# A selective-scan block on one Trainium2 core: 7 of 16 states get their increments from GpSimd and their decays in PSUM, and the input projections are spread over two places of every step

## The chip, the cores and the metric

The kernel runs on one core of a Trainium2 chip. The metric is the device time of one execution in microseconds; before the change the median of three runs is 1229.4 us (1225.34 to 1230.72). Engines are written as in the profile: PE (tensor engine), DVE (vector), ACT (scalar), POOL (GpSimd), SP (the queue that issues DMAs).

## The reference, cut to what matters

16 images and texts are embedded into 16 x 141 tokens of 192 features. A layer norm and a bidirectional Mamba block follow, then a router and a mixture of 8 experts (top 2). All of it is float32. The Mamba block, once per direction:

```python
xz = einsum('bld,ed->ble', x, in_w);  u, z = split(xz)       # 384 channels each
u  = silu(causal depthwise conv of width 4 over u)
dt, Bm, Cm = split(u @ xproj_w.T)                            # 12, 16, 16
delta = softplus(dt @ dt_w.T + dt_b)
h[t] = exp(delta[t]*A) * h[t-1] + delta[t]*Bm[t]*u[t]        # 16 states per channel
y[t] = sum_n h[t,n]*Cm[t,n] + u[t]*D
out  = (y * silu(z)) @ out_w.T                               # added to the residual
```

## The kernel before, in words

**Staging.** An item `it` is 4 batches in one direction (`it` = 2g+d, g = 0..3, d = 0, 1), so there are 8 items. An item has KI = 12 steps `k`; step k treats batch k//3 and 128 of the 384 channels (m = k%3). Channels lie on partitions; a step holds 16 states x 141 tokens = 2256 columns. While item `it` is scanned, the inputs of item it+1 are made: projections of u and z, convolution, x_dbl, dt, softplus. Every engine has its own instruction list in program order, and semaphores tie the lists together. Items 1 to 6 run inside or beside a loop over g; the last item makes no further inputs and interleaves layer norm and router instead.

**A step.** ACT writes 16 decays exp(delta*A) into `dA` (SBUF, two buffers), one instruction per state (`decay`, L502), for step k as soon as scan k-2 has ended. DVE runs `scan` (L1103: x = dA*x + inc over all 2256 columns), then `mult_b` for k+1 (L1090: inc = du*B into PSUM, inc has one buffer, so it follows the scan), then `mult_c` (L1110: the last 2 states times C). POOL multiplies the other 14 states by C (L1417). PE's `sum_states` (L757, L761, L764) adds D*u and the 16 states of step k-2 with 17 matmuls against diagonal or identity matrices into `py`, one PSUM bank that three steps fill. A float32 matmul is two PE instructions in the profile. DVE's `finish` (L1128) multiplies the full py by silu(z) at steps 4, 7 and 10 and, for the last batch, at step 1 of the next item; the first `sum_states` of the next batch waits for it. `X` (scan output) has three buffers: scan k waits for `sum_states` of k-3.

**Other work in the lists.** PE: `in_proj` (L677, 8 instructions for one of the 3 parts of u or z), `conv` (L710, 16 instructions), `xproj` (L720), `dt_proj` (L734), `out_proj` (L745, parts of 24 and 12 instructions) all write the same two banks `pg`, so each waits until its predecessor there has been read: by ACT's copies `copy_u`, `copy_conv`, `copy_dt`, `copy_z`, or by DVE's `add_out` (L1137). ACT also runs Silu, Abs, Exp and Ln over 1692 columns with a table load at every change of set. DVE runs `softplus_add` (L1115) and `softplus_mult` (L1121) and a third of the convolution (L1071). SP's `load_chunk` (L323) broadcasts B and C rows of one batch, two DMAs of 1128 KB into one of two slots, as soon as the batch two before is used up.

Of the kernel before, what the change touches and what calls it, by code (L numbers as in the profile page):

```python
# [34 lines left out]
MD = DI // 128  # L35
# [4 lines left out]
CM = 14  # L40
CM_LAST = 6
# [4 lines left out]
CP = 2  # L46
KI = GB * MD
CW = NS * L
PADL = L + 6
# [33 lines left out]
def fusion_kernel(nc, a, out):  # L83
    ctx = ExitStack()
    with ctx:  # L85
# [26 lines left out]
        diag_conv = sb("diag_conv", [128, CP, 4, 128])  # L112
# [9 lines left out]
        dA = dAf.rearrange("p (s n) -> p s n", s=2)  # L122
# [67 lines left out]
        inc = px[:, 0:5, :].rearrange("p a n -> p (a n)")[:, 0:CW]  # L190
# [25 lines left out]
        zero_col = sem("zero_col")  # L216
# [19 lines left out]
        PARTS = ((0, 80), (80, TP))  # L236

# [24 lines left out]
        def by_pool(it, k, last):  # L262

            return CM_LAST if last and k == KI - 1 else CM

# [7 lines left out]
        def _(sp):  # L273
# [36 lines left out]
            def load_chunk(g, d, b):  # L310
                it, s = 2 * g + d, b % 2
                need(sp, dbu_d, KI * it + MD * (b - 2) + MD)
                apart(sp)
                need(sp, hc_vec, KI * it + MD * (b - 2) + MD)
# [67 lines left out]
            sp.wait_ge(hc_vec, KI * (2 * NG - 1) + 3 * MD)  # L382
# [22 lines left out]
        def _(act):  # L405
# [9 lines left out]
            def copy_u(it, m, src=pg):  # L415

                act.wait_ge(u_mm, MD * it + m + 1)
                if m < CP:
                    need(act, conv_mm, CP * (it - 1) + m + 1)
                else:  # L420
                    need(act, conv_d, it)
# [3 lines left out]
            def first_tap(it, s, d):  # L425

                m, o = CP, 0 if d == 0 else 6
                need(act, du_d, it - 1)
                need(act, dA_rdy, KI * (it - 1))
                act.wait_ge(u_cp, MD * (it + 1))  # L430
                nc.scalar.activation(delta[:, s, m, :].rearrange("p (b t) -> p b t", b=GB), upad[:, m, :, o:o + L], ACT.Identity,
                                     bias=chan[:, d, 0, m:m + 1], scale=conv_w[:, d, m, 0:1]).then_inc(tap_act, 1)

            def conv_taps(it, d):

                need(act, conv_mm, CP * it)
                for m in range(CP):
                    for k in range(4):
                        last = nc.scalar.activation(diag_conv[:, m, k, :], ident[:, :], ACT.Copy, scale=conv_w[:, d, m, k:k + 1])
                last.then_inc(taps_rdy, 1)  # L440

            def copy_conv(it, s, d, m, src=pg):

                act.wait_ge(conv_mm, CP * it + m + 1)
                nc.scalar.activation(halves(delta[:, s, m, :]), src[:, :, 0:HG], ACT.Identity, bias=chan[:, d, 0, m:m + 1]).then_inc(c_cp, 1)

            def silu_u(it, s):

                act.wait_ge(c_cp, CP * (it + 1))
                act.wait_ge(conv_d, it + 1)  # L450
# [42 lines left out]
            def decay(it, s, d, k):  # L493
# [5 lines left out]
                rows = dA[:, k % 2, :].rearrange("p (n t) -> p n t", n=NS)  # L499
                t0, t1 = (1, L) if d == 0 else (0, L - 1)  # L500
                for n in range(NS):
                    last = nc.scalar.activation(rows[:, n, t0:t1], delta[:, s, m, b * L + t0:b * L + t1], ACT.Exp,  # L502
                                                scale=negA[:, d, m, n:n + 1])
                last.then_inc(dA_rdy, 1)

            def early_steps(it, k, e):

                if k == 0:
                    copy_u(it + 1, 0)
                    conv_taps(it + 1, e)  # L510
                if k == 1:
                    copy_u(it + 1, 1)
                    copy_u(it + 1, 2)
                    first_tap(it + 1, e, e)
# [5 lines left out]
            def late_steps(it, k, e):  # L520

                if k == 5:
                    silu_u(it + 1, e)
                if k == 6:
                    copy_dbl(it + 1)
                if k == 7:
                    copy_dt(it + 1, e, e, 0)
                    copy_dt(it + 1, e, e, 1)
                if k == 8:
                    copy_dt(it + 1, e, e, 2)  # L530
                    softplus_exp(it + 1, e)
                if k == 9:
                    softplus_ln(it + 1, e)
                    copy_z(it + 1, e, 0)
                if k == 10:
                    copy_z(it + 1, e, 1)
                if k == 11:
                    copy_z(it + 1, e, 2)
# [14 lines left out]
            def group(g, last):  # L553
                for d in range(2):
# [3 lines left out]
                    for k in range(KI):  # L558
                        decay(it, d, d, k)
# [3 lines left out]
                        early_steps(it, k, e)  # L563
                        if begins(it) and k == 4:
                            silu_z(0, 0)
                        late_steps(it, k, e)
# [23 lines left out]
            conv_taps(0, 0)  # L590
# [7 lines left out]
            first_tap(0, 0, 0)  # L598
            copy_conv(0, 0, 0, 0, pair[1])
            copy_conv(0, 0, 0, 1, pair[0])  # L600
            silu_u(0, 0)
# [41 lines left out]
        def _(pe):  # L643
# [38 lines left out]
            def proj_u(g, d, m):  # L682
                it = 2 * g + d
                if m == 0:
                    pe.wait_ge(z_cp, MD * it)
                else:
                    pe.wait_ge(u_cp, MD * it + m)
# [10 lines left out]
            def conv(it, d, m, dst=pg):  # L698

                if m == 0:  # L700
                    pe.wait_ge(taps_rdy, it + 1)
                    pe.wait_ge(u_cp, MD * it + (2 if begins(it) else 3))
                elif begins(it):
                    pe.wait_ge(u_cp, 3)
                else:
                    pe.wait_ge(c_cp, CP * it + m)
                for half in range(2):
                    for k in range(4):
                        o = k if d == 0 else 6 - k
                        last = nc.tensor.matmul(dst[:, half, 0:HG], diag_conv[:, m, k, :],  # L710
# [39 lines left out]
            def sum_states(it, d, k, last=False):  # L750

                b, m = k // MD, k % MD
                cm = by_pool(it, k, last)
# [5 lines left out]
                pe.wait_ge(hc_vec, KI * it + k + 1)  # L759
                for n in range(cm, NS):  # L760
                    nc.tensor.matmul(dst, ident[:, :], X[:, k % 3, n * L:(n + 1) * L], start=False, stop=False, skip_group_check=True)  # L761
                pe.wait_ge(hc_pool, KI * it + k + 1)
                for n in range(cm):
                    end = nc.tensor.matmul(dst, ident[:, :], X[:, k % 3, n * L:(n + 1) * L],  # L764
                                           start=False, stop=(n == cm - 1), skip_group_check=True)
# [41 lines left out]
            def early_inputs(it, n, e, k, late, prev):  # L807

                if k == 0 and not late:
                    proj_u(*n, 0)  # L810
                if k == 0 and late:
                    proj_u(*n, 1)
                if k == 1 and late:
                    proj_u(*n, 2)
                if k in (1, 2) and late:
                    conv(it + 1, e, k - 1)
                if prev and k == 3 and late:
                    pe.wait_ge(c_cp, CP * (it + 2))
                    out_proj(it - 1, e, 0)
                if prev and k == 4 and late:  # L820
                    pe.wait_ge(h_add, 2 * it - 1)
                    out_proj(it - 1, e, 1)

            def late_inputs(n, k, late):

                if k == 5 and late:
                    xproj(*n)
                if k == 6 and late:
                    dt_proj(*n, 0)
                if k == 7 and not late:  # L830
                    dt_proj(*n, 1)
# [651 lines left out]
```

## Time and profile before

| what | value |
|---|---|
| median of 3 runs | 1229.4 us |
| profiled execution | 1224.97 us, span 1222.9 us |
| PE busy | 1014.3 us (83%) |
| DVE busy | 1021.6 us (84%) |
| ACT busy | 779.6 us (64%) |
| POOL busy | 565.0 us (46%) |
| HBM read | 96.01 MB |

The span falls into a prologue (to about 91 us), the scan stage of 8 items (to about 935 us) and the router and expert stage (to the end). Inside the scan stage one item takes about 103 us. "Busy" is per engine; matmul ends are modelled; PEclk is the clock granted to the tensor engine as a share of 2.4 GHz.

### The profile page before, as it was taken

How to read it: one execution, taken by the hardware profiler on the slowest of the kernel's cores; microseconds unless marked ns; L12 is line 12 of the kernel's file. 1: busy time of each engine (PE TensorE's matmuls, PEld its weight loads, DVE VectorE, ACT ScalarE, POOL GpSimd, SP SyncE). 2: the span in 40 equal slices, each digit the busy share in tenths (PEclk: the TensorE clock that was granted, in tenths of full speed). 3: DMA queues.
4: the chain of work that ended last, by engine and by line, in shares of the span. 5: the costliest groups of instructions: out<-in, count | busy, mean ns of one | idle time of the engine just before them, and what ended most of it. 6: DMA issues, size and time to landing. Idle time of an engine off the chain costs nothing. (4 is left out here: it accounts for less than half of the span.)

```text
span 1222.9 us, 18513 instructions
## 1 busy us (share of the span) xinstructions
PE 1014.3 (83%) x6422; PEld 915.5 (75%) x6422; DVE 1021.6 (84%) x1024; ACT 779.6 (64%) x2092; POOL 565.0 (46%) x192
## 2 busy tenths in 40 slices
PE   3978779898897979788897798965899449999997
PEld 2856668777776867787786787855788339999996
DVE  2668999999999999999999999899975665665563
ACT  0377998798869869787977986875461103333332
POOL 1003555455445454545545545444542056666664
PEclk8967899999988999999899899887888659999999
DMA  8240332223322223222233222330341912223232
GB/s 196 62 158 1 108 123 77 76 83 108 116 79 76 77 84 137 88 76 79 77 99 131 76 77 76 104 117 31 128 127 31 290 36 41 40 39 42 43 40 26
DMA packets 40454, 106.21 MB, mean 87 GB/s; under 512 B 10413, under 2 KB 27583, under 8 KB 32190
## 3 DMA queue, kind: packets, MB, share of 16 engines
q1 hardware_dynamic: 30718, 95.60, 24.3%
q0 software_dynamic: 9520, 9.61, 5.5%
q8 instruction: 42, 0.69, 0.2%
q14 instruction: 30, 0.25, 0.1%
q10 hardware_dynamic: 144, 0.07, 0.0%
HBM read 96.01 MB, written 8.44 MB: 85 GB/s over the span
## 5 line engine op out<-in xcount | busy, mean ns | idle before, releaser
L1417 POOL TENSOR_TENSOR work<-work 128x1974 f32<-128x1974 f32 x96 | 417.6, 4351 | 511.4 <-DVE work L1110 511.4
L502 ACT ACTIVATE work<-acts,negA 128x140 f32<-128x140 f32 x1536 | 474.0, 399 | 31.9 <-DVE work L1103 31.7
L1103 DVE TENSOR_TENSOR_SCAN work<-work,px 128x2256 f32<-128x2256 f32 x96 | 465.2, 4846 | 13.9 <-ACT work L502 11.7
L764 PE MATMUL px<-work,ident 128*128 128x141 f32 x2672 | 372.2, 300 | 6.1 <-POOL work L1417 6.0
L764 PEld LDWEIGHTS px<-work,ident 128*128 128x128 f32 x2672 | 364.2, 206 | 8.5 <-POOL work L1417 8.0
L1090 DVE TENSOR_TENSOR px<-acts,work 128x2256 f32<-128x2256 f32 x96 | 241.0, 2511 | 2.9
L677 PE MATMUL pg<-xT,work 96*128 (+1 forms) x360 | 105.8, 441 | 25.8 <-ACT acts L459 14.7
L1401 POOL DMA_INDIRECT out<-acts,xp_w x43 | 88.5, 2058 | 75.4 <-DMA out<-acts,xp_w 65.1
L677 PEld LDWEIGHTS pg<-xT,work 96*128 96x128 f32 x360 | 70.7, 206 | 46.9 <-issue 30.8
L757 PE MATMUL px<-acts,diagD 128*128 128x141 f32 x192 | 49.0, 341 | 68.0 <-DVE acts L1128 68.0
L631 ACT ACTIVATE acts<-pg,acts 128x128 f32<-128x128 f32 x132 | 38.9, 365 | 103.1 <-PE pg L954 103.1
L757 PEld LDWEIGHTS px<-acts,diagD 128*128 128x128 f32 x192 | 36.8, 215 | 87.2 <-DVE acts L1128 76.1
L945 PE MATMUL px<-acts 128*128 128x192 f32 x516 | 93.0, 330 | 0.0
L945 PEld LDWEIGHTS px<-acts 128*128 128x128 f32 x516 | 81.7, 190 | 3.2 <-ACT acts L631 0.3
L631 ACT ACTIVATE acts<-px,acts 128x128 f32<-128x128 f32 x126 | 37.1, 365 | 65.8 <-PE px L954 65.8
L761 PE MATMUL px<-work,ident 128*128 128x141 f32 x400 | 76.0, 321 | 0.0
L1321 DVE COPY acts<-work 96x1536 f32 x43 | 41.1, 956 | 39.8 <-DVE acts L1346 38.5
L710 PE MATMUL pg<-upad,diag_conv 128*128 128x282 f32 x240 | 62.2, 412 | 5.4 <-ACT upad L422 5.4
L761 PEld LDWEIGHTS px<-work,ident 128*128 128x128 f32 x400 | 66.2, 224 | 0.0
L954 PE MATMUL pg<-acts 96*128 96x128 f32 x528 | 65.2, 282 | 0.5 <-DVE acts L1337 0.5
L954 PEld LDWEIGHTS pg<-acts 96*128 96x128 f32 x528 | 64.2, 198 | 0.9 <-DVE acts L1337 0.9
L710 PEld LDWEIGHTS pg<-upad,diag_conv 128*128 128x128 f32 x240 | 45.6, 194 | 20.0 <-ACT upad L422 4.7
(165 smaller groups left out, 1097.0 us busy)
## 6 DMA issues: line engine op xcount, KB each, us to landing
work<-bc_rows SPq DMA_DIRECT2D x64, 1128.0 KB, 8.4
work<-in_W2b SPq DMA_DIRECT2D x8, 579.0 KB, 10.3
work<-in_W1T SPq DMA_DIRECT2D x8, 576.0 KB, 9.7
work<-in_patches SPq DMA_DIRECT2D x1, 2304.0 KB, 23.2
out<-h SPq DMA_DIRECT2D x1, 1440.0 KB
normalised<-acts SPq DMA_DIRECT2D x2, 480.0 KB
work<-in_patches SPq DMA_DIRECT2D x1, 768.0 KB, 8.0
work<-in_b SPq DMA_DIRECT2D x8, 96.0 KB, 11.0
```

Of the source, the lines that this page charges most:

```text
L502: last = nc.scalar.activation(rows[:, n, t0:t1], delta[:, s, m, b * L + t0:b * L + t1], ACT.Exp, scale=negA[:, d, m, n:n + 1])
L677: last = nc.tensor.matmul(dst[:, half, 0:HG], in_w[0:KD, d, c, 128 * m:128 * (m + 1)], xT[0:KD, c, bass.ds(g * GT + half * HG, HG)], start ...
L710: last = nc.tensor.matmul(dst[:, half, 0:HG], diag_conv[:, m, k, :], upad[:, m, 2 * half:2 * half + 2, o:o + L], start=(k == 0), stop=(k = ...
L757: nc.tensor.matmul(dst, diagD[:, d, m, :], us[:, d, m, b * L:(b + 1) * L], start=(m == 0), stop=False, skip_group_check=True)
L761: nc.tensor.matmul(dst, ident[:, :], X[:, k % 3, n * L:(n + 1) * L], start=False, stop=False, skip_group_check=True)
L764: end = nc.tensor.matmul(dst, ident[:, :], X[:, k % 3, n * L:(n + 1) * L], start=False, stop=(n == cm - 1), skip_group_check=True)
L945: last = nc.tensor.matmul(px[:, 2 + s % 2, 0:D], mid[:, s % 2, f, :], w2[s % 2][:, D * f:D * (f + 1)], start=(f == 0), stop=(f == FM - 1))
L954: last = nc.tensor.matmul(pair[s % 2][:, 2 * f // FM, ST * (f % (FM // 2)):ST * (f % (FM // 2) + 1)], w1[s % 2][0:KD, c, 128 * f:128 * (f ...
L1090: nc.vector.tensor_tensor(by_state(inc), du[:, s, m, b * L:(b + 1) * L].unsqueeze(1).to_broadcast([128, NS, L]), by_state(bc[:, b % 2, 0, ...
L1103: nc.vector.tensor_tensor_scan(x, dec, add, 0.0, ALU.mult, ALU.add).then_inc(scan_d, 1)
L1401: pool.indirect_dma_start(out, bass.IndirectOffsetOnAxis(to_now[:, s:s + 1], 0), ye[:, s], None, compute_op=ALU.add).then_inc(ye_st[s], 16)
L1417: nc.gpsimd.tensor_tensor(x, x, bc[:, b % 2, 1, 0:o], ALU.mult).then_inc(hc_pool, 1)
```

## The change

- The states are divided: NP = 7 "pool states" and 9 "own states". Per step the scan is two DVE instructions. For the pool states the decays lie in PSUM (`dA_p`, one buffer, written by ACT's `psum_decays` after the previous pool scan), the increments in SBUF (`inc_p`, two buffers, written by POOL's new `mult_b`). For the own states the decays stay in SBUF and the increments in PSUM.
- DVE's `mult_b` covers 9 states and reads du from a copy in PSUM (`copy_drive`). POOL does the C multiplication of all 16 states in two instructions (DVE takes the 9 own states only in the very last step), so POOL has three instructions per step, DVE has no `mult_c`.
- All three parts of the convolution run on PE; DVE's taps and ACT's `first_tap` go; each part has its own `conv_taps`.
- PE does input work ahead of and behind each `sum_states`; ACT makes its copies between the own and the PSUM decays or after both. `add_out` moves to the start of step 0 and, in step 2, between `copy_drive` and the own scan. Projection 0 of u waits for that first `add_out`.
- `softplus_add` moves from step 9 to the end of step 8.

```diff
-CM = 14
-CM_LAST = 6
-CP = 2
+CP = MD
+NP = 7
+PW = NP * L
+DW = CW - PW
...
-        inc = px[:, 0:5, :].rearrange("p a n -> p (a n)")[:, 0:CW]
+        inc = px[:, 0:3, :].rearrange("p a n -> p (a n)")[:, 0:DW]
+        drive = px[:, 2, DW - 2 * 512:DW - 2 * 512 + L]
+        dA_p = px[:, 3:5, :].rearrange("p a n -> p (a n)")[:, 0:PW]
...
+            def psum_decays(it, s, d, k):            # ACT
...
+                if k == 0:
+                    act.wait_ge(zero_col, 2 * it + 1)
+                else:
+                    act.wait_ge(scan_p, KI * it + k)
+                rows = by_state(dA_p)
+                for n in range(NP):
+                    last = nc.scalar.activation(rows[:, n, t0:t1], step, ACT.Exp, scale=negA[:, d, m, n:n + 1])
+                last.then_inc(dAp_rdy, 1)
...
+            def between_decays(it, k, e):
+                if k == 1:
+                    copy_u(it + 1, 0)
+                if k == 2:
+                    copy_u(it + 1, 2)
+                if k == 4:
+                    copy_conv(it + 1, e, e, 2)
+                if k == 6:
+                    copy_dt(it + 1, e, e, 0)
+                if k == 7:
+                    copy_dt(it + 1, e, e, 2)
+                if k == 8:
+                    copy_z(it + 1, e, 0)
+                if k == 9:
+                    copy_z(it + 1, e, 1)
+            def after_decays(it, k, e):
+                if k < 2:
+                    if k == 1:
+                        copy_u(it + 1, 1)
+                    conv_taps(it + 1, e, k)
+                if k == 2:
+                    copy_conv(it + 1, e, e, 0)
+                    conv_taps(it + 1, e, 2)
+                if k == 3:
+                    copy_conv(it + 1, e, e, 1)
+                if k == 4:
+                    silu_u(it + 1, e)
+                if k == 5:
+                    copy_dbl(it + 1)
+                if k == 6:
+                    copy_dt(it + 1, e, e, 1)
+                if k == 7:
+                    softplus_exp(it + 1, e)
+                if k == 8:
+                    softplus_ln(it + 1, e)
+                if k == 9:
+                    copy_z(it + 1, e, 2)
+                if k == 11:
+                    silu_z(it + 1, e)
...
+            def inputs_ahead(it, n, e, k, prev):     # PE, before sum_states(k - 2)
+                if prev and k == 0:
+                    pe.wait_ge(z_cp, MD * (it + 1))
                     out_proj(it - 1, e, 0)
+                if k == 1:
+                    proj_u(*n, 1, prev)
+                if k in (2, 3):
+                    conv(it + 1, e, k - 2, prev=prev)
+                if k == 5:
+                    xproj(*n)
+                if k == 6:
+                    dt_proj(*n, 1)
+                if k == 9:
+                    proj_z(*n, 2)
+            def inputs_behind(it, n, e, k, prev):    # PE, after it
+                if k in (0, 1):
+                    proj_u(*n, 2 * k, prev)
+                if prev and k == 2:
+                    pe.wait_ge(c_cp, CP * (it + 1) + 1)
                     out_proj(it - 1, e, 1)
+                if k == 3:
+                    conv(it + 1, e, 2)
+                if k in (5, 6):
+                    dt_proj(*n, 2 * (k - 5))
+                if k in (7, 8):
+                    proj_z(*n, k - 7)
...
                     for k in range(KI):              # DVE
-                        scan(it, d, k)
+                        if prev and more and k == 0:
+                            add_out(g - 1 if d == 0 else g, it - 1, 0)
+                        scan_pool_states(it, d, k)
+                        if k + 1 < KI:
+                            copy_drive(it, d, k + 1)
+                        elif more:
+                            copy_drive(it + 1, e, 0)
+                        if prev and more and k == 2:
+                            add_out(g - 1 if d == 0 else g, it - 1, 1)
+                        scan_own_states(it, d, k)
...
-                        if more and k == 2:
-                            conv(it + 1, e, e)
-                        if prev and more and k == 3:
-                            add_out(g - 1 if d == 0 else g, it - 1, 0)
-                        if more and k == 9:
-                            softplus_mult(it + 1, e)
-                        mult_c(it, k, not more)
+                        if more and k == 8:
+                            softplus_add(it + 1, e)
+                        if final(k, not more):
+                            mult_c(it, k)
...
+                    for k in range(KI):              # POOL
+                        pool.wait_ge(scan_p, KI * it + k + 1)
+                        mult_c(k, slice(0, PW)).then_inc(hc_p, 1)
+                        if k + 2 < KI:
+                            mult_b(it, d, k + 2)
+                        elif more:
+                            mult_b(it + 1, 1 - d, k + 2 - KI)
+                        if not final(k, not more):
+                            pool.wait_ge(scan_d, KI * it + k + 1)
+                            mult_c(k, slice(PW, CW)).then_inc(hc_pool, 1)
```

## Rows read from the trace of the kernel before

**Rows 1.** Page, first part: busy us (share of the span) and instructions by engine.
```profile
PE 1014.3 (83%) x6422; PEld 915.5 (75%) x6422; DVE 1021.6 (84%) x1024; ACT 779.6 (64%) x2092; POOL 565.0 (46%) x192
```

**Rows 2.** Timeline of DVE, item 3 into 4: start us, us, instruction.
```profile
405.23 0.07 DVE L1080 MEMSET work<- 128x16 f32 x1
...
434.66 0.94 DVE L1137 TENSOR_TENSOR h<-h,pg 94x768 f32 x1
...
448.68 0.53 DVE L1137 TENSOR_TENSOR h<-h,pg 94x384 f32 x1
...
451.90 4.85 DVE L1103 TENSOR_TENSOR_SCAN work<-work,px 128x2256 f32<-128x2256 f32 x1
456.78 2.52 DVE L1090 TENSOR_TENSOR px<-acts,work 128x2256 f32<-128x2256 f32 x1
...
481.68 1.90 DVE L1115 SCALAR_TENSOR_TENSOR acts<-acts 128x1692 f32<-128x1692 f32 x1
...
492.86 0.57 DVE L1128 TENSOR_TENSOR acts<-px,acts 128x423 f32<-128x423 f32 x1
...
508.68 0.07 DVE L1080 MEMSET work<- 128x16 f32 x1
```

**Rows 3.** Groups by line and shape: busy us, mean ns, idle before and releaser.
```profile
L1103 DVE TENSOR_TENSOR_SCAN work<-work,px 128x2256 f32<-128x2256 f32 x96 | 465.2, 4846 | 13.9 <-ACT work L502 11.7 <-PE px L764 2.2
L1417 POOL TENSOR_TENSOR work<-work 128x1974 f32<-128x1974 f32 x95 | 415.7, 4376 | 509.4 <-DVE work L1110 509.4
L1090 DVE TENSOR_TENSOR px<-acts,work 128x2256 f32<-128x2256 f32 x96 | 241.0, 2511 | 2.9
L1110 DVE TENSOR_TENSOR work<-work 128x282 f32<-128x282 f32 x95 | 42.2, 444 | 0.0
L1417 POOL TENSOR_TENSOR work<-work 128x846 f32<-128x846 f32 x1 | 2.0, 1973 | 2.1 <-DVE work L1110 2.1
```

**Rows 4.** Timeline of PE in the same item.
```profile
408.70 2.06 PE L677 MATMUL pg<-xT,work 96*128 x8
411.49 4.08 PE L710 MATMUL pg<-upad,diag_conv 128*128 128x282 f32 x16 [0.73 <-ACT upad L422]
...
419.51 3.97 PE L710 MATMUL pg<-upad,diag_conv 128*128 128x282 f32 x16
423.31 0.40 PE L757 MATMUL px<-acts,diagD 128*128 128x141 f32 x2
...
427.42 4.06 PE L745 MATMUL pg<-out_w,acts 128*94 128x192 f32 x24
...
435.65 2.19 PE L745 MATMUL pg<-out_w,acts 128*94 128x192 f32 x12
...
493.49 0.51 PE L757 MATMUL px<-acts,diagD 128*128 128x141 f32 x2 [4.17 <-DVE acts L1128]
...
494.54 4.98 PE L764 MATMUL px<-work,ident 128*128 128x141 f32 x28
```

**Rows 5.** Busy time by stretch: length, PE, PEld, DVE, ACT, POOL, PEclk, DMA share, GB/s.
```profile
493.50:500.00 6.50, 6.02 (x34) 5.80 (x34) 6.50 (x3) 6.47 (x17) 3.71 (x1) 0.74 0.01 4
```

**Rows 6.** Timeline of ACT in the same item.
```profile
442.17 4.94 ACT L502 ACTIVATE work<-acts,negA 128x140 f32<-128x140 f32 x16
...
467.79 1.62 ACT L484 ACTIVATE acts<-acts 128x1692 f32<-128x1692 f32 x1
...
475.92 1.28 ACT L491 ACT_TABLE_LOAD   x1
```

**Rows 7.** Timeline of DVE behind the router.
```profile
978.27 1.75 DVE L1293 TENSOR_TENSOR xT<-acts,upad 94x1536 bf16<-94x1536 bf16 x1
979.94 2.40 DVE L1295 TENSOR_TENSOR acts<-acts,upad 94x516 bf16<-94x516 bf16 x1
```

**Rows 8.** Timeline of POOL in the same stretch.
```profile
978.43 3.35 POOL L247 TENSOR_TENSOR acts<-acts 94x1032 bf16<-94x1032 bf16 x1 [43.35 <-DVE acts L1295]
```

**Rows 9.** Line L323 (loads of B and C) from 100 to 820 us.
```profile
DMA to landing us min/median/max: 6.2/7.6/10.1
```

More of the change, by code:

```diff
@@ L260, in score_cols, with final @@
             return pg[0:TP, n // 4, 2 * D + 3 * NE * (n % 4):2 * D + 3 * NE * (n % 4 + 1)]
-        def by_pool(it, k, last):
-            return CM_LAST if last and k == KI - 1 else CM
+        def final(k, last):
+            return last and k == KI - 1
         def of_batch(x, b):
@@ L417, in copy_u, with conv_taps @@
                 act.wait_ge(u_mm, MD * it + m + 1)
[L418 to L421, printed above, removed]
+                need(act, conv_mm, CP * (it - 1) + m + 1)
                 nc.scalar.activation(upad[:, m, :, 3:3 + L].rearrange("p (a b) t -> p a b t", a=2),
                                      src[:, :, 0:HG].rearrange("p a (b t) -> p a b t", b=2), ACT.Copy).then_inc(u_cp, 1)
[L425 to L439, printed above, removed]
+            def conv_taps(it, d, m):
+                need(act, conv_mm, CP * (it - 1) + m + 1 if m < 2 else CP * it + m - 1)
+                if CP > 2 and m == 0:
+                    need(act, conv_mm, CP * it)
+                for k in range(4):
+                    last = nc.scalar.activation(diag_conv[:, m % 2, k, :], ident[:, :], ACT.Copy, scale=conv_w[:, d, m, k:k + 1])
                 last.then_inc(taps_rdy, 1)
@@ L498, in decay @@
                 need(act, scan_d, KI * it + k - 1)
-                rows = dA[:, k % 2, :].rearrange("p (n t) -> p n t", n=NS)
                 t0, t1 = (1, L) if d == 0 else (0, L - 1)
-                for n in range(NS):
-                    last = nc.scalar.activation(rows[:, n, t0:t1], delta[:, s, m, b * L + t0:b * L + t1], ACT.Exp,
-                                                scale=negA[:, d, m, n:n + 1])
+                step = delta[:, s, m, b * L + t0:b * L + t1]
+                rows = by_state(dA[:, k % 2, :])
@@ L504, in decay @@
+                for n in range(NP, NS):
+                    last = nc.scalar.activation(rows[:, n - NP, t0:t1], step, ACT.Exp, scale=negA[:, d, m, n:n + 1])
                 last.then_inc(dA_rdy, 1)
-            def early_steps(it, k, e):
+            def psum_decays(it, s, d, k):
+                b, m = k // MD, k % MD
+                t0, t1 = (1, L) if d == 0 else (0, L - 1)
+                step = delta[:, s, m, b * L + t0:b * L + t1]
                 if k == 0:
+                    act.wait_ge(zero_col, 2 * it + 1)
[5 more added lines that the diff above has]
+                last.then_inc(dAp_rdy, 1)
@@ L558, in group @@
                     for k in range(KI):
[L559 removed]
+                        own_decays(it, d, d, k)
+                        if more:
+                            between_decays(it, k, e)
+                        psum_decays(it, d, d, k)
                         if not more:
@@ L758, in sum_states @@
                                  start=(m == 0), stop=False, skip_group_check=True)
[L759 to L763, printed above, removed]
+                pe.wait_ge(hc_p, KI * it + k + 1)
+                for n in range(NS):
+                    if n == NP and final(k, last):
+                        pe.wait_ge(hc_vec, 1)
+                    elif n == NP:
+                        pe.wait_ge(hc_pool, KI * it + k + 1)
                     end = nc.tensor.matmul(dst, ident[:, :], X[:, k % 3, n * L:(n + 1) * L],
-                                           start=False, stop=(n == cm - 1), skip_group_check=True)
+                                           start=False, stop=(n == NS - 1), skip_group_check=True)
                 end.then_inc(y_mm, 1)
@@ L1086, in mult_b @@
                     dve.wait_ge(du_d, it + 1)
+                need(dve, dbu_d, KI * it + k)
+                nc.vector.tensor_copy(drive, du[:, s, m, b * L:(b + 1) * L]).then_inc(drive_cp, 1)
+            def mult_b(it, s, k):
+                b, m = k // MD, k % MD
+                dve.wait_ge(drive_cp, KI * it + k + 1)
                 if m == 0:
@@ L1157, in group @@
                             finish(it, d, (k - 4) // MD)
-                        if prev and more and k == 5:
-                            add_out(g - 1 if d == 0 else g, it - 1, 1)
                         if not more and k in (3, 4):
```

170 lines of the change are left out of this document (70 added, 100 removed).

## The prediction, made before the changed kernel ran

> **What bounds the kernel now.** I read the page first: DVE and PE are both above 80% busy, ACT follows, POOL works under half of the time [rows 1]. The timeline of DVE says how this splits by stage. Between the two small memsets that follow the first scan of an item lie 508.68 - 405.23 = 103.45 us, the period of one item [rows 2]; there are 8 items in a span of 1222.9 us. Within an ordinary step DVE starts a scan, 4.88 us later the B multiplication, and then the C multiplication [rows 2]. With the group means 4.846, 2.511 and 0.444 us [rows 3], and about 0.1 us of overlap at hand-overs where nothing is awaited, a step is 7.7 us; 12 steps are 92 us, and finish, add_out, softplus and convolution taps make up most of the rest. DVE's scan waited only 13.9 us in 96 steps and its B multiplication 2.9 us [rows 3]: the scan stage is bound by DVE. POOL is idle for 509 us before its multiplication, always waiting for DVE [rows 3]: that is the reserve which the change spends. PE has little reserve: one `sum_states` takes 427.42 - 423.31 = 4.11 us [rows 4], 49 us of an item before any projection.
>
> **The change, engine by engine.** DVE. The scan of 2256 columns becomes 987 + 1269. At 4.846 us for 2256 and a start-up of 0.15 us (what the two multiplications of rows 3 leave: (2511 - 444)/(2256 - 282) = 1.047 ns per column, 149 ns fixed) these are 2.20 and 2.79 us. The B multiplication over 1269 columns is 0.149 + 1.33 = 1.48 us. The drive copy of 141 columns is not in the trace; it lies between nothing and the 0.44 us of the 282-column row [rows 3]; 0.30 us by the same line. A step is then 6.55 us instead of 7.7. Taps (2.4 us an item) go as well. Alone, DVE would need some 86 us an item.
>
> POOL. From 4376 and 1973 ns for 1974 and 846 columns [rows 3] follow 2.13 ns per column and 0.17 us fixed: 2.27 + 2.27 + 2.87 = 7.4 us a step, 89 us an item. This is more than DVE needs but less than the period of today, so POOL does not bind at 103 us.
>
> ACT. 16 decays are 4.94 us [rows 6] and stay. A third copy of a convolution result (about 0.7 us) and four diagonals more replace the first tap: about +1 us. Decays to PSUM are nowhere in the trace; the nearest row is 4.94/16 = 0.31 us each to SBUF [rows 6]. Above, I allow that row plus 0.05 us, below, minus 0.05 us, 0.35 us a step either way, and take the row. The Trainium skill (ScalarE: Activation LUTs, the pipeline for one element) says PSUM is ScalarE's lower-latency destination, which gives no number here and leans to the lower bound.
>
> PE. One more convolution part: 423.31 - 419.51 = 3.80 us an item [rows 4].
>
> **The order, which decides.** PE's single result area pg and the single bank py make a serial chain. After own scan 10, finish must empty py before sum_states 9 may start; today PE waits 4.17 us there [rows 4]. From then on PE runs, in the new order: sum 9, out_proj part 0, sum 10, u0, [ACT copy] u1, sum 11, u2, [ACT copy] conv 0, sum 0, out_proj part 1, conv 1, sum 1, conv 2. Today the same list runs beside DVE, since nothing on DVE waits for its end: the adds come at steps 3 and 5 and Silu at step 5. After the change two links pull it onto DVE's path. The add of part 1 stands ahead of own scan 2, so DVE stops at step 2 until PE has got there. The copy of convolution part 2 stands ahead of the PSUM decays of step 4, and pool scan 4 needs these. The length of the chain, from the end of own scan 10 to the start of pool scan 4:
>
> - finish 0.57 [rows 2]; five sums at 4.11 = 20.55; out_proj part 0: 431.3 - 427.4, 3.9;
> - u0 and u2 with their copies 411.49 - 408.70 = 2.79 each, u1 1.9: 7.5 [rows 4]; conv 0 and 1 at 3.80, conv 2 to its end 3.97: 11.6 [rows 4];
> - out_proj part 1 to its end 2.19 [rows 4], the add 0.53 [rows 2], hand-overs 0.1: 2.8, for conv 1 waits for that add;
> - copy 0.7, seven decays 7/16 of 4.94 = 2.16: 2.9;
> - the first sum after the wait ran 494.54 + 4.98 - 493.49 = 6.0 us [rows 4] at a granted clock of 0.74 [rows 5]: 1.9 more, as PE will again have waited.
>
> Sum 51.7 us, in which DVE has only five and a half steps, some 38 us. From pool scan 4 to the end of own scan 10, ACT is the longer one at three places:
>
> - 4 to 5: Silu between two table loads, 1.28 + 1.62 + 1.28, and 16 decays 4.94 [rows 6]: 9.1;
> - 5 to 6 and 6 to 7: DVE steps 6.55 each: 13.1;
> - 7 to 8: Abs and Exp 3.2, 4.94, one copy 0.6: 8.7;
> - 8 to 9: Ln with two loads 4.2, 4.94, one copy 0.6: 9.7;
> - 9 to 10: a DVE step, softplus_mult 1.83 (483.5 - 481.68 for its twin of the same size [rows 2]), and a wait for the lock below, 1.0: 9.4;
> - own scan 10 ends 5.2 after pool scan 10 starts.
>
> Sum 55.2; the item takes 106.9 us, against 103.45 now: +3.4.
>
> **The lock.** Today POOL works only under the scan, and no DVE instruction with two SBUF inputs meets it. Behind the router two do: POOL's multiplication issued at 978.43 ends at 981.78, 1.76 us after DVE's earlier one at 980.02, and DVE's next, of 516 columns, takes 2.40 us, ending 0.56 us after POOL's [rows 7, 8]. Each waits out the other. The Trainium skill (SBUF, Who interferes with whom) has the same rule, an exclusive lock for a whole instruction when DVE has two SBUF inputs and GpSimd reads; by it the scans and multiplications of the change, one operand of each in PSUM, never meet it, and the trace agrees. What is left are the two softplus instructions of an item, each 0 to 2.9 us of waiting (POOL's longest); one lies on the path, 1.0 taken.
>
> **Transfers.** Today a B/C slot has two steps for its load. Now POOL asks for the new rows one step and one instruction after it frees the slot, 7.4 + 2.3 = 9.7 us. Landing takes 7.6, at most 10.1 us [rows 9], and the second of two DMAs is issued half a microsecond later. It just fits, and POOL has slack of 14 us an item, so I cost it at nothing; were POOL bound, up to 1 us per load and 4 an item.
>
> **The sum.** Items 1 to 6 have the whole chain: 6 x 3.4 = +20. Item 0 has no out_proj of a predecessor: about -1.5. The last item has neither inputs nor an early add; it gains about 3 us at its start and 1.1 us a step until the router's chain on PE takes over at step 5, less lock waits of its 18 normalisations: -8. The prologue has the third convolution in line: +3.8. Together +14 on 1225.0 (span 1222.9 and 2.1 around it) = 1239; on the median 1229.4, which is 4.4 higher, 1243. I take 1241.
>
> **Rivals.** *The slow terms fall out.* PE keeps its full clock (-1.9), no lock wait (-1.0), decays to PSUM 0.05 shorter in the ACT-bound steps (-1.2): 102.8, or down to 101.5 with shorter copies; times 6 to 7, and the -6 of the ends: 1205 to 1225. For it: each term comes from one row. Chance 0.22. *The chain does not bind.* If PE were ahead of the two links, POOL would set the pace: 12 x 7.4 + two lock waits of 1.9 = 93 us, 7 x 10 less, with the ends some 1154 us. Against it: the list above is 43 us of matmuls alone that can't start before finish 10. It decides if S(4) minus own scan 10 falls under 40 us. Chance 0.12. The skill's advice (GPSIMD Engine Reference, Performance versus the Vector engine) to leave elementwise work on DVE would speak against even that. *DVE pays for PSUM on both sides.* The B multiplication reads and writes PSUM; no row has this. If it ran at half rate, +1.3 us in the four DVE-bound steps, or if both softplus waits were 2.9: 110 to 113 us, 1260 to 1290. Chance 0.13. *Loads come late*, at 1 to 2 us each once POOL is the bound: 1250 to 1290, chance 0.10. My forecast, 1226 to 1257, has 0.43.
>
> **Chances and range.** What can be told from no change is about 0.5%, 6 us: 1223 to 1236. Faster: 0.12, 0.14 of the first rival and 0.01 of my own: 0.27. Same: 0.08 and 0.12, 0.20. Slower: 0.31, 0.12 and 0.10: 0.53. The range leaves out the fast rival and the upper end of the slow ones: 1200 to 1275.
>
> **What would show it.** Item period 105 to 108 us; DVE busy some 84 us of it, its idle time ahead of the add of step 2 (released by PE) and ahead of pool scans 4, 5, 8 and 9 (released by ACT); PE without a gap from sum 9 to conv 2; POOL busy about 89 us an item and never the releaser of DVE; instructions of 2.2, 2.8, 1.5 and 0.3 us on DVE. I am wrong if DVE reaches the add of step 2 later than PE, or if the period is under 100 us.

## The result: 5.0% slower

The changed kernel takes 1288.8 us (median of 4 runs, 1287.9 to 1290.5) against 1227.4 us: a ratio of 1.050, 95% interval 1.047 to 1.054. Forecast were 1241 us and 1200 to 1275. The sign was right and so was the place of the first part; the size was not: +61 us instead of +14.

The first part of the page shows what was moved; it answers to [rows 1]:

```profile
PE 1053.1 (82%) x6550; PEld 944.5 (73%) x6550; DVE 932.3 (72%) x1105; ACT 786.6 (61%) x2124; POOL 843.5 (66%) x383
```

DVE has 89 us less to do and POOL 278 us more, and yet the span grew from 1222.9 to 1286.8 us. For the seven items that have a successor, one stretch of the windows view (from the memset after the first scan of item 0 to that of item 7; columns as in [rows 5]) of the kernel before and then of the changed kernel:

```profile
95.81:818.08 722.27, 612.53 (x3758) 543.00 (x3759) 702.00 (x342) 599.39 (x1573) 367.58 (x84) 0.93 0.26 88
```

```profile
99.55:881.56 782.01, 653.69 (x3901) 573.81 (x3900) 624.35 (x413) 604.53 (x1600) 614.27 (x253) 0.90 0.24 82
```

An item takes 782.0/7 = 111.7 us instead of 103.2, and no engine fills it: PE is busy 93.4 us of it, DVE 89.2, POOL 87.8, ACT 86.4. Before, DVE was busy 100.3 of 103.2. So the bound is no engine now but the order in which they wait for each other. What DVE waits for in the scan stage, by the view of waits (total us, times, longest):

```profile
DVE work L1118 <- ACT px L509: 101.7, 42, 5.2
DVE h L1166 <- PE pg L767: 50.1, 12, 5.7
```

L509 is `psum_decays`, L1166 `add_out`. POOL does not appear. The prediction put waits at the add of step 2 and ahead of pool scans 4, 5, 8 and 9. They stand at the first four; pool scan 9 does not wait, and pool scans 1, 2 and 7 and the add of step 0 wait too. From the timeline of DVE, one item (comparable to [rows 2]):

```profile
414.13 2.78 DVE L1118 TENSOR_TENSOR_SCAN work<-work,px 128x1269 f32<-128x1269 f32 x1
...
453.41 0.55 DVE L1166 TENSOR_TENSOR h<-h,pg 94x384 f32 x1 [5.73 <-PE pg L767]
...
469.03 2.21 DVE L1118 TENSOR_TENSOR_SCAN work<-px,work 128x987 f32<-128x987 f32 x1 [4.15 <-ACT px L509]
...
478.18 2.21 DVE L1118 TENSOR_TENSOR_SCAN work<-px,work 128x987 f32<-128x987 f32 x1 [2.16 <-ACT px L509]
...
484.79 2.20 DVE L1118 TENSOR_TENSOR_SCAN work<-px,work 128x987 f32<-128x987 f32 x1
...
494.92 2.21 DVE L1118 TENSOR_TENSOR_SCAN work<-px,work 128x987 f32<-128x987 f32 x1 [3.44 <-ACT px L509]
...
503.43 2.21 DVE L1118 TENSOR_TENSOR_SCAN work<-px,work 128x987 f32<-128x987 f32 x1 [1.52 <-ACT px L509]
...
510.06 4.58 DVE L1144 SCALAR_TENSOR_TENSOR acts<-acts 128x1692 f32<-128x1692 f32 x1
514.56 2.20 DVE L1118 TENSOR_TENSOR_SCAN work<-px,work 128x987 f32<-128x987 f32 x1
...
519.58 3.37 DVE L1150 TENSOR_TENSOR acts<-acts 128x1692 f32<-128x1692 f32 x1
...
524.26 2.20 DVE L1118 TENSOR_TENSOR_SCAN work<-px,work 128x987 f32<-128x987 f32 x1
```

Pool scans 4 to 10 start at 469.03, 478.18, 484.79, 494.92, 503.43, 514.56 and 524.26. Against the forecast:

| stretch | forecast | this item | all items |
|---|---|---|---|
| end of own scan 10 to pool scan 4 | 51.7 | 52.1 | 52.0 to 54.3 |
| 4 to 5 (Silu) | 9.1 | 9.15 | 9.1 to 9.2 |
| 5 to 6 | 6.55 | 6.6 | 6.6 |
| **6 to 7 (dt)** | **6.55** | **10.1** | 8.4 to 10.1 |
| 7 to 8 (Abs, Exp) | 8.7 | 8.5 | 8.5 |
| **8 to 9 (Ln, softplus_add)** | **9.7** | **11.1** | 11.1 |
| 9 to 10 (softplus_mult) | 9.4 | 9.7 | 9.7 |
| pool scan 10 to the end of own scan 10 | 5.2 | 5.1 | 5.1 |
| item | 106.9 | 112.4 | 110.3 to 114.7 |

The two bold rows make 5.0 us in this item. Step 6 to 7 takes 10.1 us in four of the seven items and 8.4 to 8.5 in the other three. Why it is long, in the timeline of PE:

```profile
481.99 1.91 PE L756 MATMUL pg<-dbl,dt_w 12*128 12x282 f32 x4 [1.62 <-ACT acts L470]
483.83 0.84 PE L778 MATMUL px<-acts,diagD 128*128 128x141 f32 x2
484.46 6.33 PE L786 MATMUL px<-work,ident 128*128 128x141 f32 x32
490.73 1.22 PE L756 MATMUL pg<-dbl,dt_w 12*128 12x282 f32 x4
```

and of ACT:

```profile
491.98 0.73 ACT L470 ACTIVATE acts<-pg,chan 128x564 f32<-128x564 f32 x1 [4.59 <-PE pg L756]
```

PE does dt part 1, a sum, dt part 2; ACT's copy of part 2 waits 4.6 us for it and stands ahead of the PSUM decays of step 7. It is the third link of the kind that the prediction found twice. The sum runs 6.9 us instead of 4.1, at a lowered clock; windows view, the sum's stretch:

```profile
483.80:490.70 6.90, 6.90 (x35) 6.76 (x34) 6.80 (x5) 3.59 (x11) 6.90 (x4) 0.61 0.28 72
```

0.61 of 2.4 GHz is a mix of the two levels, 1.2 and 2.4 GHz. In the 7.3 us up to 479.1 the clock had been 1.00; then come dt part 0, a gap of 1.6 us and dt part 1, which itself takes 1.91 us instead of 1.21. In the three shorter items the gap is the same, dt part 1 takes 1.2 to 1.5 us and the sum 5.7 to 6.0.

So the link and the clock act together. The sum's 2.8 us and the 0.7 of dt part 1 are 3.5 us, and step 6 to 7 is 3.55 us over its forecast. At the full clock the link costs next to nothing: in two items of the kernel of experiment 2, where the copy stands at the same place and the clock stayed at 1.00, the sum took 4.2 us and step 6 to 7 6.8 us.

Over the seven items the clock went from 0.93 to 0.90 (third column from the right in the two windows rows further up).

The other lengthened stretch is the lock, by which DVE and POOL wait out each other's instructions [rows 7, 8]. DVE's softplus_add takes 4.58 us instead of 1.90 [rows 2], softplus_mult 3.37. The timeline of POOL shows what they met:

```profile
509.98 2.88 POOL L1457 TENSOR_TENSOR work<-work 128x1269 f32<-128x1269 f32 x1
...
519.09 2.08 POOL L1451 TENSOR_TENSOR work<-acts,work 128x987 f32<-128x987 f32 x1
521.13 4.55 POOL L1457 TENSOR_TENSOR work<-work 128x1269 f32<-128x1269 f32 x1
```

DVE's add, issued at 510.06, sat out POOL's instruction to 512.86 and then ran 1.8 us. At 519.58 its multiplication waited for the POOL instruction that ends at 521.17, and POOL's next, issued at 521.13, was held in turn: 4.55 us for 2.88 us of work.

### The profile page after: what moved, and what is told of

The parts are those of the page before. It is cut to its first block and busy times, and to the rows that moved or that the text cites. A ratio compares the mean times of both kernels' runs of the same rounds, so it can differ in the third digit from the quotient of the medians.

```text
span 1286.8 us, 19235 instructions
## 1 busy us (share of the span) xinstructions
PE 1053.1 (82%) x6550; PEld 944.5 (73%) x6550; DVE 932.3 (72%) x1105; ACT 786.6 (61%) x2124; POOL 843.5 (66%) x383
## 5 line engine op out<-in xcount | busy, mean ns | idle before, releaser
L1457 POOL TENSOR_TENSOR work<-work 128x987 f32<-128x987 f32 (+1 forms) x191 | 503.4, 2639 | 205.7 <-DVE work L1118 205.6
L786 PE MATMUL px<-work,ident 128*128 128x141 f32 x3072 | 425.9, 300 | 0.0
L1118 DVE TENSOR_TENSOR_SCAN work<-px,work 128x987 f32<-128x987 f32 x96 | 211.8, 2207 | 114.5 <-ACT px L509 110.8
L495 ACT ACTIVATE work<-acts,negA 128x140 f32<-128x140 f32 x864 | 270.9, 400 | 1.7 <-DVE work L1118 1.4
L1118 DVE TENSOR_TENSOR_SCAN work<-work,px 128x1269 f32<-128x1269 f32 x96 | 267.1, 2782 | 0.0
L1451 POOL TENSOR_TENSOR work<-acts,work 128x987 f32<-128x987 f32 x96 | 202.2, 2107 | 84.1 <-DVE acts L1150 84.1
L509 ACT ACTIVATE px<-acts,negA 128x140 f32<-128x140 f32 x672 | 209.2, 365 | 39.8 <-DVE work L1118 35.4
L1111 DVE TENSOR_TENSOR px<-px,work 128x1269 f32<-128x1269 f32 x96 | 142.3, 1483 | 5.4
L649 ACT ACTIVATE acts<-pg,acts 128x128 f32<-128x128 f32 x132 | 38.8, 365 | 102.8 <-PE pg L978 102.8
L732 PE MATMUL pg<-upad,diag_conv 128*128 128x282 f32 x352 | 90.9, 411 | 10.3 <-ACT upad L422 5.6
L732 PEld LDWEIGHTS pg<-upad,diag_conv 128*128 128x128 f32 x352 | 66.3, 193 | 31.7 <-issue 8.4
## 6 DMA issues: line engine op xcount, KB each, us to landing
work<-in_W1T SPq DMA_DIRECT2D x8, 576.0 KB, 10.1
```

The lines of the kernel that those rows point to most:

```text
L495: last = nc.scalar.activation(rows[:, n - NP, t0:t1], step, ACT.Exp, scale=negA[:, d, m, n:n + 1])
L509: last = nc.scalar.activation(rows[:, n, t0:t1], step, ACT.Exp, scale=negA[:, d, m, n:n + 1])
L732: last = nc.tensor.matmul(dst[:, half, 0:HG], diag_conv[:, m % 2, k, :], upad[:, m, 2 * half:2 * half + 2, o:o + L], start=(k == 0), stop= ...
L1111: nc.vector.tensor_tensor(by_state(inc), drive.unsqueeze(1).to_broadcast([128, NS - NP, L]), by_state(bc[:, b % 2, 0, PW:]), ALU.mult).the ...
L1118: return nc.vector.tensor_tensor_scan(x, dec, add, 0.0, ALU.mult, ALU.add)
L1451: nc.gpsimd.tensor_tensor(by_state(inc_p[:, k % 2, :]), du[:, s, m, b * L:(b + 1) * L].unsqueeze(1).to_broadcast([128, NP, L]), by_state(b ...
```

## The experiments

The medians are of 4 runs each (10 where named); the kernel before ran 1224.5 to 1227.4 beside them. "Item" is the stretch between the same memsets over seven items, divided by seven; in the changed kernel 111.7 us. It is of the profiled execution, and so are the stretches in the table behind experiment 8, which splits the seven items of each kernel.

**1. The add of step 2.**

```diff
-                        if prev and more and k == 2:
-                            add_out(g - 1 if d == 0 else g, it - 1, 1)
                         scan_own_states(it, d, k)
+                        if prev and more and k == 2:
+                            add_out(g - 1 if d == 0 else g, it - 1, 1)
```

> Base is the changed kernel (1288.8 us). The add of out_proj part 1 stands behind own scan 2 instead of ahead of it. Chain theory (PE's list from finish 2 of the last item to convolution part 2 sets when pool scan 4 can start): DVE does its own scan of 2.8 us while it would wait, so the wait ahead of the add falls from 5.7 to about 2.9 us, the wait ahead of pool scan 4 grows from 4.2 to about 7 us, the item stays at 112.4 us and the time within 3 us of 1288.8. Rival (the wait at the add is itself the cost): 2.8 us an item over six items, about 1272 us.

Measured 1289.6 us, item 111.8. The waits of DVE, to be held against those above:

```profile
DVE work L1118 <- ACT px L509: 119.6, 42, 7.1
DVE h L1166 <- PE pg L767: 34.2, 12, 4.3
```

16 us left the one row and 18 came to the other; the longest wait for the PSUM decays is now 7.1 us. The largest single wait of DVE in an item was worth nothing: the theory held. What binds in this stretch is PE's list.

**2. The copy of convolution part 2.**

```diff
-                if k == 4:                       # between_decays
-                    copy_conv(it + 1, e, e, 2)
...
                 if k == 4:                       # after_decays
+                    copy_conv(it + 1, e, e, 2)
                     silu_u(it + 1, e)
```

> Base is the changed kernel. ACT's copy of convolution part 2 stands behind the PSUM decays of step 4, just ahead of Silu. Chain theory: Silu still needs the copy, and only the 2.2 us of PSUM decays leave the path between the copy and Silu: 7 items x 2.1, about 1274 us; the wait ahead of pool scan 4 is gone and one of similar size stands ahead of pool scan 5. Rival (the wait ahead of pool scan 4, 4.2 us, is all there is): 7 x 4.2 gone, about 1260 us.

Measured 1270.2 us, item 109.3: 18.6 us less, where theory said 15 and the rival 29. In the same item as above pool scan 4 starts without waiting and pool scan 5 waits 3.9 us. Up to pool scan 5 the seven items got 12.2 us shorter, 1.7 an item: removing a wait of 4.15 us brought somewhat less than the 2.2 us of decays that lay in line. Another 4.9 us came in step 6 to 7, where the clock fell less over the seven items.

**3. The copy of dt part 2.** The same edit with `copy_dt(it + 1, e, e, 2)` at k == 7, to ahead of `softplus_exp`.

> Base is the changed kernel. ACT's copy of dt part 2 stands behind the PSUM decays of step 7, just ahead of Abs and Exp. Theory: dt_proj 1, the sum at a lowered clock and dt_proj 2 are a serial chain of PE and ACT that ends in Abs; only the 2.2 us of PSUM decays leave the path: 7 x 2.1, about 1274 us. Rival (the 3.4 us wait ahead of pool scan 7 goes whole): 7 x 3.4, about 1265 us. If the dt chain were not on the path: no change.

Measured 1270.3 us, item 109.4, between the theory's 1274 and the first rival's 1265. The trace sides with that rival: step 6 to 7 takes 6.6 us in all seven items, so the whole excess of 19.7 us is gone from it, and the stretch up to pool scan 4 grew by 3.3 us in all. The dt chain is on the path; it was missing in my sum.

**4. Less PE work in the chain.** Convolution part 2 computes one of its four taps (three are left out).

```diff
+                taps = 1 if m == 2 else 4
...
-                    for k in range(4):
+                    for k in range(taps):
```

> Base is the changed kernel. Convolution part 2 on PE keeps one of its four taps, so three quarters of its matmuls (2.85 us an item) are left out. Chain theory: the time falls by the whole of it in each of the seven items that have a successor, 17 to 20 us, to about 1270 us. Rival (DVE with ACT's load, or POOL, sets the period and PE only fills gaps): no change, PE's idle time grows by 2.85 us an item.

Measured 1266.9 us, item 109.1. Of the 22 us, 4.0 lie in the prologue and 18.4 in the seven items, where 20 us of matmuls were left out: nearly all of it, as the theory had it. POOL's and DVE's work were not touched: PE's serial list sets the time, though PE is idle 18 us of an item.

**5. POOL's share.** Each POOL instruction of a step treats 141 columns instead of 987 or 1269; the rest is left out.

> Base is the changed kernel (1288.8 us). Each of POOL's three multiplications of a step treats one state (141 columns) instead of 7 or 9; the other columns are left out. POOL then needs some 1.4 us a step and holds the shared path for 0.5 us at most. Theory (the two softplus instructions wait out POOL's instruction, 2.7 and 1.5 us an item, of which the first is partly covered by ACT's Ln): steps 8 and 9 shorten by 2.7 us together, 7 items, about 1268 us; the other steps keep their lengths. Rival (POOL's pace sets the item): over 60 us gone. Rival (the lock costs nothing on the path): no change.

Measured 1264.9 us, item 108.5. With 87% of POOL's column work gone, only 24 us are gained: POOL's speed is not the bound. The softplus instructions are back at their length; group by line, against the 4.58 us above:

```profile
L1145 DVE SCALAR_TENSOR_TENSOR acts<-acts 128x1692 f32<-128x1692 f32 x8 | 15.3, 1911 | 0.0
```

Steps 8 to 9 and 9 to 10 shortened by 1.5 us each (9.7 and 8.2), 20 us over seven items, where I expected 19. Step 6 to 7 shortened too, in the item looked at by 1.6 us (8.5): dt part 1 ran at its full rate there, so the clock's part of that step depends on timing before it. That made 6.2 us in all, and the first stretch gave back 4.4.

**6. Both copies moved.**

> Base is the changed kernel, with both copies moved: convolution part 2 behind the PSUM decays of step 4 and dt part 2 behind those of step 7. Theory: the two lie one after the other on the path, so their gains of 18 us each add up: about 1252 us, still slower than the kernel before. Rival (one hides the other): about 1270 us.

Measured 1263.1 us, item 108.9. The gains did not add up; the result lies between the theory (1252) and the rival (1270), nearer to the rival. In the seven items the two copies alone brought 17.1 and 16.4 us and together 19.8. Of the 13.7 us that are missing, 4.9 had already come in step 6 to 7 with the convolution copy alone. Another 8.3 came back one step later: in six of the seven items pool scan 8 now waits 3.1 us and its step takes 10.0 to 10.1 us, for in the item looked at the sum of the dt chain still ran 6.6 us, and Abs and Exp wait for dt part 2 behind it.

**7 and 8. Filler for the clock.** Nine matmuls that nothing reads, in PE's gap ahead of sum 9, without and with both copies moved.

```diff
+                if k == 11:
+                    pe.wait_ge(z_cp, MD * (it + 2))
+                    for i in range(9):
+                        nc.tensor.matmul(pg[:, 0, 0:HG], ident[0:KD, :], xT[0:KD, 0, 0:HG], start=True, stop=True)
```

> Base is the changed kernel (1288.8 us). In the gap of PE ahead of sum_states 9 (5.9 us, waiting for finish 2) nine matmuls of 282 columns, about 4.3 us, are issued into the free result area; nothing reads them. If the sum after the gap is long (6.1 us against 4.1) because PE had idled and its clock was granted at a lower level, it runs at 4.2 us and the whole chain from finish 2 is 1.9 us shorter: 7 items, about 1275 us. Rival (the clock falls for another reason, or the sum is long because of its operands): no change, or 1 us an item more.

> The changed kernel with both copies moved behind the PSUM decays (1263 us) and the filler matmuls ahead of sum_states 9. The filler acts at the start of the chain and the copies at its middle, so by the chain theory its 13 us come on top: about 1250 us. Still slower than the kernel before (1225 us), since Silu, dt, Exp and Ln stay in line with PE's list.

Measured 1281.3 and 1243.3 us, items 110.8 and 105.5. More work on PE made the kernel faster, by 7.5 us and by 20. The granted clock over the seven items rose from 0.90 to 0.93, and from 0.90 to 0.94. Alone it is half of what I expected: in the item looked at, a gap of 1.75 us was left and the sum behind it still took 5.8 us; in three of seven items 0.4 us or less was gained and 1.5 to 1.7 us in the other four. With the copies moved the first stretch got 15.2 us shorter instead of 3.6, and step 7 to 8 6.0 us. Why the filler reaches more items there was not separated.

The seven items of each kernel by stretch, in us, summed (first line: item 0 alone; second line: items 1 to 6):

| stretch | changed | 2: conv copy | 3: dt copy | 4: one tap | 5: POOL | 6: both copies | 7: filler | 8: both and filler |
|---|---|---|---|---|---|---|---|---|
| memset to pool scan 4 | 34.5 | 32.9 | 33.7 | 34.8 | 34.6 | 33.1 | 34.6 | 33.2 |
| own scan 10 to pool scan 4 | 315.7 | 291.5 | 319.0 | 299.2 | 320.1 | 294.2 | 312.1 | 279.0 |
| 4 to 5 | 64.0 | 77.6 | 64.0 | 64.0 | 64.0 | 77.6 | 64.0 | 77.6 |
| 6 to 7 | 65.9 | 61.0 | 46.2 | 62.8 | 59.7 | 46.2 | 62.6 | 46.2 |
| 7 to 8 | 59.6 | 59.6 | 60.5 | 59.6 | 59.2 | 68.8 | 59.6 | 62.8 |
| 8 to 9 | 77.9 | 78.0 | 77.9 | 77.9 | 67.7 | 77.9 | 78.0 | 75.0 |
| 9 to 10 | 67.9 | 67.9 | 67.9 | 67.9 | 57.6 | 67.9 | 67.9 | 68.4 |
| all, with the rest | 782.0 | 764.9 | 765.6 | 763.7 | 759.3 | 762.2 | 775.2 | 738.6 |

**9. One part of the change alone.** The kernel before with all of the convolution on PE: `CP = 3`, DVE's taps and `first_tap` gone, the third part ahead of the sum of step 3, its copy at step 4.

> Base is the kernel before (1227 us): only one part of the change, all of the convolution on PE, with the old order of everything else; the third part is ahead of the sum of step 3 and its copy ends step 4. Theory (DVE binds the kernel before, and PE's chain there has a few us to spare ahead of Silu of step 5): DVE loses 2.4 us an item, 7 items, prologue +1: about 1211 us. Rival (PE's chain is now 3.8 us longer and makes Silu and the decays of step 6 late): no gain, 1227 us or more.

Measured 1250.1 us, 2.1% slower (1.7 to 2.5%), against my expectation of 1211. DVE's busy time fell from 702.0 to 686.8 us over seven items, and the item grew to 106.4 us. Its longest wait shows why:

```profile
DVE h L1141 <- PE pg L747: 30.7, 6, 5.2
```

3.8 us more in PE's list made the add of step 3 wait 5.2 us. The kernel before was closer to PE's chain than I took it to be.

**10. The same, with that add behind scan 4.**

```diff
-                        if prev and more and k == 3:
+                        if prev and more and k == 4:     # behind scan 4
                             add_out(g - 1 if d == 0 else g, it - 1, 0)
```

> Base is the kernel before with all of the convolution on PE (1250 us). There DVE waits 5.2 us in each of six items at the add of out_proj part 0 in step 3, as PE gets there 3.8 us later. Here that add stands behind scan 4. The wait is gone from there; Silu of step 5 still stands ahead of the decays of step 6 and starts only after out_proj part 1, so most of it comes back as a wait of scan 6: about 1243 us. Rival (the wait at the add was all): 1220 us.

Measured 1229.3 us (10 runs), ratio 1.0025 (1.0001 to 1.005), item 103.7. Nearly all of experiment 9's loss was this one wait: the rival (1220) was nearer than the theory (1243). What remains is no gain: DVE has 2 us less to do in an item and waits for PE at `finish` (23.8 us in all) and at scans (7.7).

**11. And Silu behind the decays of step 6.**

> The same, and ACT's Silu stands behind the decays of step 6 instead of ahead of them (the copy of x_dbl follows it). ACT makes those decays while it would wait for out_proj part 1. DVE is then free of both waits and has 2.4 us an item less to do than in the kernel before: item 101 us against 103.2, time 1210 to 1218 us, faster than both kernels. If PE's chain still binds: 1235 us or more.

Measured 1252.0 us against 1210 to 1218; the other case that I had named, 1235 us or more, came. ACT's list is in order: behind Silu stands the copy of x_dbl, and it now has to sit out `xproj`:

```profile
ACT dbl L468 <- PE pg L721: 55.8, 7, 8.6
```

That is 8 us an item in which ACT makes no decays; in experiment 10 this wait was 15.6 us in all, for the decays of step 6 lay ahead of it. But there ACT waited 42.9 us ahead of Silu, which is gone here: the two waits together are no longer than before (56.1 against 58.5 us). The wait moved, and where the 23 us come from was not separated.

**12. The other part alone.** The kernel before with du copied to PSUM and all 16 states times C on POOL (`CM = 16`, a `tensor_copy(drive, ...)` ahead of the B multiplication).

> Base is the kernel before: du of a step is copied to PSUM ahead of the B multiplication, so this one has a single SBUF input, and POOL multiplies all 16 states by C (2256 columns, about 5.0 us). Theory: 0.44 us of C multiplication against 0.28 us of copy, 0.15 to 0.2 us a step or 16 us in all are gained, and softplus pays for meeting POOL's long instruction with up to 5 us twice an item: 1211 to 1270 us, most likely 1230. Rival (no lock, or DVE first each time): 1211 us.

Measured 1263.0 us, 3.0% slower, item 107.5, where I had thought 1230 most likely. The step did not shorten, though the copy costs 0.29 us against 0.44: a plain step takes 7.78 us against 7.74, as between a B multiplication and the next scan there is now no C multiplication to cover the hand-over. The instructions with two SBUF inputs pay for meeting POOL's 5.1 us: softplus_mult takes 3.7 us instead of 1.9, a convolution tap 1.44 instead of 0.80. That is 3.7 of the 4.3 us by which the item grew.

No version beat the kernel before.

## Why the prediction was wrong in size

- **DVE loses work, is no longer the bound: right.** Durations of 2.21, 2.78, 1.48 and 0.28 us against 2.20, 2.79, 1.48 and 0.30. Reading and writing PSUM in one multiplication costs nothing (rival 3's first half, refuted).
- **POOL: right.** 2.28, 2.11 and 3.00 us on average, 7.4 us a step, never the one DVE waits for. Experiment 5 shows it. The fast rival (POOL's pace, 1154 us) fell with it.
- **Transfers: right.** POOL waits for no load; landing took 7.7 us, at most 10.1, as before.
- **Decays to PSUM** took 2.18 us for seven, the SBUF rate (nine in 2.82). The instruction's own mean is 365 ns instead of 400 for the own states' decays to SBUF. The Trainium skill (ScalarE: Activation LUTs, Step-by-step: what each stage is for) calls PSUM the lower-latency destination; the two means agree with it, but nothing came of it in a series.
- **PE's serial list and its two links: right**, 52.1 us against 51.7 in the item shown and 52.6 on average; experiments 1, 2 and 4 show it: a DVE wait halved without effect, decays taken out of line, matmuls taken out of line.
- **The step that failed** is "5 to 6 and 6 to 7: DVE steps 6.55 each". Between 6 and 7 there is a third link of the same kind, dt part 1, sum, dt part 2, copy, PSUM decays: 10.1 us in four items, 8.4 to 8.5 in three. I had listed `copy_dt` in the diff and put nothing on what it waits for, and I had put a lowered clock on the first sum after finish alone. The sum of this link ran at 0.60 to 0.75 of the full clock in every item. Together they cost 20.0 us in seven items, 2.9 each. Experiment 3 shows the link on the path; the two items of experiment 2 at full clock show that without the fall it costs 0.2 us. Why the clock falls later in some items, at the same gaps, stays open.
- **The lock was mis-sized.** I put 1.0 us on one of the two softplus instructions. Measured are 2.7 us at the add and 1.5 at the multiplication: 8 to 9 became DVE's and 1.4 us longer, 10.0 us in seven items, and 9 to 10 0.3 us longer, 2.1 us. Experiment 5 shows it. By the rule of the Trainium skill (SBUF — State Buffer, Who interferes with whom) the wait is what is left of POOL's instruction, up to all of it; the trace agrees, 2.8 us of 2.88.
- **Item 0: wrong.** I gave it -1.5 us; it takes 110.8 against 102.8. It has no out_proj, but its convolution copies come late all the same: DVE waits 3.1, 4.6 and 5.2 us ahead of pool scans 2, 3 and 4, and from the memset to pool scan 4 it takes 34.5 us against 35.5 in the others. Its first convolution ran 6.5 us instead of 4.1, at a lowered clock.
- **The last item: wrong.** From its memset to the end 405.2 us against 404.8: of the -8 some 3 us came ahead of the memset and the rest did not. The 18 normalisations, 5.3 us before, took 9.2 us beside POOL. That PE's router chain then set the pace as before is my reading; how much of the rest is which was not tried.
- **The prologue: right**, the first marker at 99.55 instead of 95.81, 3.7 us against 3.8.

Added up: the forecast's seven items are 743.3 us (six of 106.9 and item 0), measured are 782.0. The 38.7 us more are 20.0 for step 6 to 7, 10.0 and 2.1 for the lock's two steps, 5.5 for the chain to pool scan 4 in items 1 to 6, 2.2 for the start of item 0 and of the last item, and -1.1 for the rest. The last item adds 8.4. I had also taken 103.45 us for every item before, and their mean is 103.2: 1.9 us. That is 48.9 of the 49.2 us between the forecast's terms (+14.7 us) and the measured +63.9 us of span.

The 1288.8 us also lie in the range of the rival "DVE pays for PSUM on both sides", 1260 to 1290 with an item of 110 to 113 us. That is luck for the larger part: its first half is refuted, and of its second, the softplus waits, came 12 of the 38.7 us.

The chance for "faster", 0.27 in all, was too generous: the length of PE's list was a sum of many rows and the link a fact of the program order. (In the sum for "slower", 0.31 and 0.12 should be 0.30 and 0.13 by the figures beside it; the total is the same.) The range ended at 1275 although the slow rivals reached 1290: it had no room for a term that I had overlooked.

## What to carry to other kernels

When copies of a background pipeline are put ahead of work that the main engine needs, every one of them is a link: list for each what it waits for, not only what it costs, and follow the serial list of the shared result buffer from its release to the last link. Price the engine's work in such a link at its lowered clock too, if it waits on the way there. The longest wait in the profile need not be worth anything, since it may only be the place where an earlier delay shows; move it before removing it. Work taken from a bound engine pays only up to the next serial chain, here 3 us away.

## What the runs showed of the hardware

- A multiplication with both PSUM source and PSUM destination ran at the rate of one with an SBUF source: 1483 ns for 1269 columns against 2511 for 2256, and 2516 for the same 2256 columns in experiment 12.
- Two engines waiting out each other's whole instructions: a DVE instruction of 1.9 us took 4.56 to 4.58 us in each of seven items beside a POOL that is 79% busy, and 1.91 us beside one that is 17% busy.
- TensorE's granted clock was lowered behind a gap of only 1.6 us between short instructions, in all seven items (sum of 6.9 us at 0.61 in the one shown); behind the same gap of 1.3 us in the kernel of experiment 2 it fell in four items and stayed at 1.00 in two, so the gap alone does not decide. Matmuls without any use, put into a gap, shortened the kernel by 7.5 to 20 us.
